# Zero-widened expert operands, turned slice products and a new copy order in a five-stage audio tower

## The chip, the cores and the metric

The kernel runs on one core of a Trainium2 chip: TensorE (PE in the profile), VectorE (DVE), ScalarE (ACT), GpSimd (POOL) and SyncE (SP), each with a queue of its own. The metric is the device time of one execution in microseconds, lower is better.

## What is computed

The input is 16 sequences of 2048 x 16; 255 patches of 256 numbers each make 255 tokens of 64 features (padded to 256, two tiles of 128 rows). Then four residual blocks follow, each after a layer norm. Shortened from the reference, the three that the change touches:

```python
# slice block
slice_weights = softmax((x_mid @ W_slice + b_slice) / temp)        # 8 heads, 64 slices
slice_token = einsum('bhnc,bhng->bhgc', fx_mid, slice_weights)
slice_token = slice_token / (slice_weights.sum(axis=2)[..., None] + 1e-05)
attn = softmax(q @ k.T * SCALE)                                    # over the slices
out_x = einsum('bhgc,bhng->bhnc', attn @ v, slice_weights)
h = h + (out_x @ W_out + b_out)
# window block: windows of 64 tokens, 8 heads of 8
h = h + (softmax(q @ k.T * SCALE + rel_bias[rel_idx]) @ v @ w_proj + b_proj)
# expert block: 2 of 8 experts, probabilities renormalised
h = h + tokens + sum(combine[e] * (gelu(tokens @ w1[e] + b1[e]) @ w2[e] + b2[e]))
```

## The kernel before, in words

Five stages run one after the other, each a block in which all engines walk over the 16 sequences: tokens with convolution and q/k/v, the first attention, the slice stage (lines 1022 to 1320, from about 523 us), the window stage (1323 to 1581, from about 743 us) and the expert stage (1583 to 1809, from about 896 us to the end). In each stage every engine has a function `step(b, u, there)`, whose order of calls is the order of its queue; `pipeline` (line 364) calls it for b with `there(k)` saying whether sequence b + k exists, so one step works on several sequences at different depths. `after(engine, name, b)` waits until `name` has been signalled for sequence b; with a last argument of n it waits for sequence b - n, which frees a buffer. Engines run their own queues strictly in order.

Slice stage. PE step: x transpose (1064), scores (1117), logits (1071), weight transposes (1081) and slice products (1087), attention transposes (1126), attended products (1134), slice transposes (1097), output rows (1142), mix (1104) and value-output products (1108). The slice products hold the weights of two heads (128 columns) stationary and move 65 columns (64 features and a column of ones, whose product is the sum of the weights), 16 records for a sequence. DVE divides by that sum (1260 to 1262), PE transposes the result, ACT copies it to `stT` (1200). POOL multiplies the weights by their inverse sum (1214), which DVE makes (1249 to 1252). The normalised x comes from 381 and 384, the value-output copy from 1268, the output bias from 1292.

Window stage. PE step: scores (1387), q/k (1375) and values (1377), head transposes (1419), x transpose (1366), attention transposes (1396), output rows (1425), head products (1408). DVE adds the relative bias (1532), takes the maximum (1536), sums (1542, 1543), then copies q to `Qw` (1512), scales the heads (1550), copies the values to `Vd` (1524), normalises x (381, 384) and adds the rows (1556, 1559). ACT copies K (1457) and the transposes and takes the Exp (1475); POOL spreads K over heads to `Kd` (1486) and subtracts the maximum (1491).

Expert stage. PE step: transposes of the combine weights (1645), hidden products (1652), x transpose (1629), spread products (1660), output rows (1669) with the bias b2 (1672), logits (1636). The combine weights are held as three bf16 parts of 8 experts, so `cTh`, `expand` and `b2_parts` have 24 rows, and the matmuls 1660 and 1672 read 24 rows; every other matmul in the loops of the three stages reads 128 rows. DVE ranks (1736 to 1742), weights (1773), normalises (381, 384, 1727), adds rows (1779) and chooses (1751 to 1762). The last two stages begin with 16 filler matmuls (220).

## Time and profile before

| what | value |
|---|---|
| median of 3 runs (lowest, highest) | 1033.95 us (1032.94, 1035.11) |
| the profiled execution | 1037.84 us, of which its span is 1036.1 |
| busy PE, DVE, ACT, POOL | 790.9, 776.0, 525.7, 112.8 us |
| mean granted TensorE clock | 0.857 of 2.4 GHz |

The profile is one execution of the program, and its span reaches from the first to the last instruction. PE and DVE are each busy three quarters of it, so the share alone names no bound; the stages have to be read one by one.

### The profile page before, as it was taken

The page shows a single profiled execution, that of the slowest core. Times are in us where ns is not written, and L with a number is a line of the kernel's source. Part 1 is how long each engine was busy: PE and PEld are TensorE (multiplying, and loading weights), DVE is VectorE, ACT ScalarE, POOL GpSimd, SP SyncE. Part 2 cuts the span into 40 slices and gives each one's busy share as a digit, 9 for nine tenths or more (in the row PEclk, how much of TensorE's full clock was granted, in tenths as well). Part 3 has the DMA queues.
Part 4 walks back from the last instruction along what each step waited for, and adds up shares of the span by engine and source line. Part 5 has one row for each costly group of instructions (what it writes and reads, how often), then busy time and mean ns, then how long its engine had stood idle before and what let it go on. Part 6 is the DMA issues. An engine that isn't in the chain of part 4 may idle for free. (4 is left out here: it accounts for less than half of the span.)

```text
span 1036.1 us, 18652 instructions
## 1 busy us (share of the span) xinstructions
PE 790.9 (76%) x5658; PEld 648.8 (63%) x5670; DVE 776.0 (75%) x2476; ACT 525.7 (51%) x1196; POOL 112.8 (11%) x96
## 2 busy tenths in 40 slices
PE   8888536766767677676448899998678787599997
PEld 5776435656766667665327777777445565477776
DVE  5777667989988999873558888888378888556563
ACT  2555377888988899874014333334133343233222
POOL 2111000000000000000001121111054444000000
PEclk8999867988898988988569999999789898778777
DMA  4313000000000000000000000000000000000001
GB/s 138 112 37 153 6 5 3 7 7 7 5 5 5 8 7 6 3 6 1 1 1 1 1 0 0 0 0 1 1 1 0 0 0 2 0 1 1 0 0 41
DMA packets 54328, 14.86 MB, mean 14 GB/s; under 512 B 51088, under 2 KB 53264, under 8 KB 53392
## 3 DMA queue, kind: packets, MB, share of 16 engines
q1 hardware_dynamic: 54288, 14.37, 5.7%
q8 instruction: 20, 0.33, 0.1%
q14 instruction: 20, 0.16, 0.1%
HBM read 6.89 MB, written 1.05 MB: 8 GB/s over the span
## 5 line engine op out<-in xcount | busy, mean ns | idle before, releaser
L717 PE MATMUL psum<-QK,Qd 128*128 (+12 forms) x512 | 100.6, 355 | 57.0 <-DVE top L878 54.8
L717 PEld LDWEIGHTS psum<-QK,Qd 128*128 128x128 f32 x512 | 95.1, 234 | 68.3 <-DVE top L878 41.8
L745 PE MATMUL psum<-PT,Vm 128*128 128x128 f32 (+1 forms) x512 | 101.1, 352 | 9.3 <-issue 7.1
L1214 POOL TENSOR_TENSOR Wn<-Wn,winv 128x1024 f32<-128x1024 f32 x16 | 32.0, 2002 | 574.9 <-DVE winv L1252 574.9
L790 ACT ACTIVATE Ex<-S,top 128x256 f32<-128x256 f32 (+15 forms) x256 | 81.9, 396 | 23.5 <-DVE top L878 23.4
L878 DVE CUSTOM_DVE_ANT_0 S<-psum,causal 128x256 f32<-128x256 f32 (+15 forms) x256 | 61.4, 296 | 42.5 <-PE psum L717 37.0
L745 PEld LDWEIGHTS psum<-PT,Vm 128*128 128x128 f32 x512 | 80.9, 207 | 16.0 <-issue 10.2
L800 ACT ACTIVATE Ex<-Ex,scale 128x256 f32<-128x256 f32 (+15 forms) x256 | 78.1, 398 | 11.3 <-DVE Ex L897 11.3
L887 DVE TENSOR_TENSOR_SCAN Ex<-tables_sb,Ex 128x2176 f32<-128x2176 f32 x16 | 75.0, 4685 | 5.4 <-ACT Ex L790 5.4
L729 PE MATMUL psum<-W,S 128*128 128x128 f32 x384 | 58.8, 314 | 5.3 <-ACT PT L833 2.9
L729 PEld LDWEIGHTS psum<-W,S 128*128 128x128 f32 x384 | 53.7, 167 | 7.1 <-issue 3.1
L220 PE MATMUL psum<-fill_x,fill_w 128*128 128x512 bf16 x140 | 49.5, 436 | 9.5 <-PEq L179 7.3
L1387 PE MATMUL psum<-Kd,Qw 128*128 128x512 f32 x64 | 42.7, 803 | 17.7 <-DVE Qw L1512 11.3
L755 PE MATMUL psum<-out_wb,oT 128*128 128x64 f32 x64 | 13.6, 351 | 54.7 <-DVE oT L934 54.7
L833 ACT ACTIVATE PT<-psum 128x1024 f32<-128x1024 f32 x48 | 48.0, 1016 | 3.0 <-PE psum L729 2.6
L1652 PE MATMUL psum<-moe_xT,W 128*128 128x256 f32 x128 | 48.7, 551 | 0.0
L755 PEld LDWEIGHTS psum<-out_wb,oT 128*128 128x128 f32 x64 | 11.6, 256 | 57.8 <-issue 57.8
L905 DVE SCALAR_TENSOR_TENSOR Z<-Ex,S 128x1088 f32<-128x1088 f32 x32 | 39.7, 1278 | 4.1 <-ACT Ex L808 4.1
L1486 POOL TENSOR_TENSOR Kd<-Kw,W 128x1024 f32<-128x1024 f32 x16 | 30.5, 1909 | 92.5 <-ACT Kw L1457 92.5
L1652 PEld LDWEIGHTS psum<-moe_xT,W 128*128 128x128 f32 x128 | 35.3, 288 | 7.7
L908 DVE TENSOR_REDUCE least<-Z 128x68 f32<-128x1088 f32 x32 | 39.4, 1270 | 0.0
L1475 ACT ACTIVATE Aw<-Aw 128x1024 f32<-128x1024 f32 x16 | 16.9, 1056 | 43.0 <-POOL Aw L1491 43.0
(287 smaller groups left out, 1836.4 us busy)
## 6 DMA issues: line engine op xcount, KB each, us to landing
tables_sb<-tables SPq DMA_DIRECT2D x1, 2176.0 KB, 8.5
chunks<-x_chunks SPq DMA_DIRECT2D x16, 128.5 KB, 2.1
Qd<-S SPq DMA_DIRECT2D x2, 1024.0 KB, 4.9
Vm<-S SPq DMA_DIRECT2D x2, 1024.0 KB, 4.5
Qd<-QK SPq DMA_DIRECT2D x128, 8.0 KB
W<-weights SPq DMA_DIRECT2D x1, 1842.0 KB, 12.6
Vm<-V SPq DMA_DIRECT2D x32, 32.0 KB, 2.3
out<-h_all SPq DMA_DIRECT2D x1, 1024.0 KB, 3.9
```

Source lines behind the costliest of these rows:

```text
L220: nc.tensor.matmul(psum[:, bank, :], fill_w[:], fill_x[:], start=True, stop=True)
L717: last = t_.matmul(psum[:, (u * NB + n) % 2, at:at + SPAN[j]], Qd[:, u, j].rearrange("p h q -> p (h q)"), QK[:, bass.ds(b * ROWS, SPAN[j]) ...
L729: last = t_.transpose(psum[:, 2 + 2 * ((3 * u + c) % 2) + n // 4, (n % 4) * P:(n % 4 + 1) * P], S2[:, at:at + P], ident)
L745: last = t_.matmul(psum[:, 6 + u, kb * P:ROWS], vm[kb], mine, start=(h == 0 and kb == 0), stop=(h == H - 1 and kb == 0), skip_group_check= ...
L790: last = a.activation(Ex[:, u, OFF[j]:OFF[j] + SPAN[j]], S[:, u, OFF[j]:OFF[j] + SPAN[j]], ACT.Exp, bias=top1[:, u, k:k + 1], scale=-1.0)
L800: last = a.activation(at, at, ACT.Ln, scale=scale[:, u, k:k + 1])
L833: a.activation(mine, psum[:, bank:bank + 2, :], ACT.Copy if c == 2 else ACT.Exp, scale=1.0 if c == 2 else -1.0).then_inc(p_ready.sem, 1)
L878: last = v.tensor_tensor_reduce(S[:, u, OFF[j]:OFF[j] + SPAN[j]], psum[:, (u * NB + n) % 2, at:at + SPAN[j]], causal[:, 2 * P - SPAN[j]:], ...
L887: st.link(v.tensor_tensor_scan(Ex[:, u, 0:PACKED][:, ::-1], no_reset[:, ::-1], Ex[:, u, 0:PACKED][:, ::-1], 0.0, ALU.mult, ALU.add))
L905: st.step(v.scalar_tensor_tensor(Z[:, part], Y[:, u, part], 1e-5, S[:, u, part], ALU.max, ALU.mult))
L1387: last = t_.matmul(psum[:, SCORE_BANK + t, :], Qw[:, u, t].rearrange("p n q -> p (n q)"), Kd[:, u, t].rearrange("p h k -> p (h k)"), start ...
L1652: last = t_.matmul(psum[:, HIDDEN_BANK + c // 2, (c % 2) * ROWS:(c % 2 + 1) * ROWS], w("w1", P)[:, c * P:(c + 1) * P], xT[:, u], start=Tru ...
```

## The change

In the slice stage the products are turned: a tile of x (`xn`, widened from 65 to 128 columns, all ones from the 65th) is stationary and the weights of all 8 heads, 512 columns, move. The result lies transposed as it is wanted, with the sum of the weights on 64 further partitions. ACT makes the inverse as Exp(-Ln(sum + 1e-5)), DVE multiplies straight into `stT`, and ACT makes the row of ones. The slice transposes and `ST` are gone. The two products stand before and after the attended products; the x transpose moves two sequences ahead and behind the output rows. The copy of the value-output products moves from DVE to ACT, the output bias is added to `OW`, an eighth of it per head (the weights of a token sum to one in each of 8 heads), the DVE step has a new order, and the rows are measured one sequence later.

In the window stage the copies to `Qw` and `Vd` move from DVE to ACT, the values' PSUM tile moves to the bank of the output rows, the x tile gets a bank of its own, the projection bias becomes a row of a 128-row `proj_w` against a row of ones, the head transposes go ahead of q/k/v, and the order on DVE and ACT changes.

In the expert stage `b2_parts`, `cTh` and `expand` have 128 rows, which POOL clears once; rows 24 to 127 stay zero, so the results are the same. The matmuls 1660 and 1672 then read 128 rows.

```diff
-xn = sb(ctx, "ffn_xn", [P, 2, TT, D1])
+xn = sb(ctx, "ffn_xn", [P, 2, TT, P])
...
-slice_inv, row_stat = sb(ctx, "slice_inv", [P, 2, HP]), sb(ctx, "row_stat", [P, 2, HP])
-ST = sb(ctx, "ST", [P, 2, HP, D1])
+row_stat = sb(ctx, "row_stat", [P, 2, HP])
+slice_inv = sb(ctx, "slice_inv", [D, 2, H * G])
+out_b = sb(ctx, "ffn_out_b", [P, D])
...
             after(pe, "wn", b)
-            after(pe, "stT_sb", b, 1)
+            after(pe, "wT_sb", b, 1)
...
-            after(pe, "mixT_sb", b, 1)
-            for hp in range(HP):
-                for t in range(TT):
-                    last = t_.matmul(psum[:, SLICE_BANK, hp * D1:(hp + 1) * D1],
-                                     Wn[:, u, t, 2 * hp:2 * hp + 2, :].rearrange("p h g -> p (h g)"),
-                                     xn[:, u, t, :], start=(t == 0), stop=(t == TT - 1))
-            last.then_inc(at["slices"].sem, 1)
-
-        def transpose_slices(b, u):
-            after(pe, "slices_sb", b)
-            after(pe, "wT_sb", b)
-            wait_apart(pe)
-            for hp in range(HP):
-                last = t_.transpose(psum[0:D1, ST_BANK, hp * P:(hp + 1) * P], ST[:, u, hp, :], ident)
-            last.then_inc(at["stT"].sem, 1)
+
+        def slices(b, u, t):
+            if t == 0:
+                after(pe, "mixT_sb", b, 1)
+                after(pe, "wn", b)
+            done = t_.matmul(psum[:, SLICE_BANK, :], xn[:, u, t, :], Wn[:, u, t].rearrange("p h g -> p (h g)"),
+                             start=(t == 0), stop=(t == TT - 1))
+            if t == TT - 1:
+                done.then_inc(at["slices"].sem, 1)
...
         def mix(b, u):
             after(pe, "stT_sb", b)
+            after(pe, "stT_one", b)
+            after(pe, "wT_sb", b)
             wait_apart(pe)
...
-            if there(1):
-                transpose_x(b + 1, 1 - u)
             if there(-1):
                 scores(b - 1, 1 - u)
             if there(1):
                 logits(b + 1, 1 - u)
             if there(0):
-                slices(b, u)
+                transpose_weights(b, u)
             if there(-1):
                 transpose_attention(b - 1, 1 - u)
+            if there(0):
+                slices(b, u, 0)
             if there(-1):
                 attended(b - 1, 1 - u)
             if there(0):
-                transpose_slices(b, u)
+                slices(b, u, 1)
             if there(-1):
                 rows_out(b - 1, 1 - u)
+            if there(2):
+                transpose_x(b + 2, u)
             if there(0):
                 mix(b, u)
...
+                after(act, "slices", b)
+                after(act, "stT_sb", b, 2)
+                a.activation(slice_inv[:, u], psum[D:P, SLICE_BANK, :], ACT.Ln,
+                             bias=small_eps[D:P, 0:1]).then_inc(at["slice_log"].sem, 1)
+                after(act, "slice_log", b)
+                a.activation(slice_inv[:, u], slice_inv[:, u], ACT.Exp, scale=-1.0).then_inc(at["slice_inv"].sem, 1)
+                after(act, "slice_inv", b)
                 after(act, "scores", b, 2)
-                a.activation(stT[0:D1, u].rearrange("p h g -> p (h g)"), psum[0:D1, ST_BANK, :],
-                             ACT.Copy).then_inc(at["stT_sb"].sem, 1)
+                a.activation(stT[D:D1, u].rearrange("p h g -> p (h g)"), slice_inv[0:1, u], ACT.Identity,
+                             bias=1.0, scale=-1e-5).then_inc(at["stT_one"].sem, 1)
...
+            if there(0):
+                after(act, "vo", b)
+                after(act, "ow", b, 2)
+                a.activation(VO[0:G, u].rearrange("p h g -> p (h g)"), psum[0:G, VO_BANK, :],
+                             ACT.Copy).then_inc(at["vo_sb"].sem, 1)
...
-            sl = psum[:, SLICE_BANK, 0:HP * D1].rearrange("p (h d) -> p h d", h=HP)
-            st.link(v.tensor_scalar(slice_inv[:, u], sl[:, :, D], 1e-5, None, ALU.add))
-            st.link(v.reciprocal(slice_inv[:, u], slice_inv[:, u]))
-            v.tensor_tensor(ST[:, u], sl, bcast(slice_inv[:, u, :, None], [P, HP, D1]),
-                            ALU.mult).then_inc(at["slices_sb"].sem, 1)
...
+            after(dve, "slice_inv", b)
+            after(dve, "scores", b, 2)
+            v.tensor_tensor(stT[0:D, u].rearrange("p h g -> p (h g)"), psum[0:D, SLICE_BANK, :], slice_inv[:, u],
+                            ALU.mult).then_inc(at["stT_sb"].sem, 1)
...
+            v.tensor_tensor(OW[:, u], psum[:, SCORE_BANK, 0:HP * D].rearrange("p (h g) -> p h g", h=HP),
+                            bcast(out_b[:, None, :], [P, HP, D]), ALU.add).then_inc(at["ow_sb"].sem, 1)
 
...
-            st = Steps(dve, row_steps, 1, b)
-            st.link(v.tensor_tensor(seq_rows(h_all, b), seq_rows(h_all, b),
-                                    bcast(w("fout_b")[:, None, :], [P, TT, D]), ALU.add))
             after(dve, "rows", b)
...
+                measured(b - 2, u)
+            if there(2):
+                normalised(b + 2, u)
             if there(0):
                 slice_means(b, u)
-            if there(-1):
-                keep_ow(b - 1, 1 - u)
             if there(1):
                 weight_sums(b + 1, 1 - u)
-            if there(2):
-                normalised(b + 2, u)
             if there(-1):
                 added(b - 1, 1 - u)
-            if there(-1):
-                measured(b - 1, 1 - u)
-            if there(0):
-                keep_vo(b, u)
-        pipeline(dve, step, 2, 1)
+        pipeline(dve, step, 2, 2)
...
-                last = t_.matmul(psum[:, V_BANK, t * D:(t + 1) * D],
+            if outputs_there:
+                after(pe, "oT_sb", b, 3)
+            for t in range(TT):
+                last = t_.matmul(psum[:, ROW_BANK, V_AT + t * D:V_AT + (t + 1) * D],
...
+        def transpose_heads(b, u, values_there):
             after(pe, "heads_sb", b)
+            if values_there:
+                after(pe, "v_sb", b + 2)
...
-                                 w("a_proj", P), start=True, stop=True)
+                                 proj_w[:], start=True, stop=True)
...
+            if there(-2):
+                transpose_heads(b - 2, u, there(0))
             if there(1):
-                qkv(b + 1, 1 - u)
-            if there(-2):
-                transpose_heads(b - 2, u)
+                qkv(b + 1, 1 - u, there(-2))
+            if there(-1):
+                transpose_attention(b - 1, 1 - u)
             if there(2):
-                transpose_x(b + 2, u, there(-2))
-            if there(-1):
-                transpose_attention(b - 1, 1 - u)
+                transpose_x(b + 2, u)
             if there(-2):
                 rows_out(b - 2, u)
             if there(-1):
-                heads(b - 1, 1 - u, there(2))
-        fill(V_BANK, 16)
-        pe.wait_ge(ready, 1)
+                heads(b - 1, 1 - u)
+        fill(X_BANK, 16)
+        pe.wait_ge(ready, 3)
...
+        def keep_q(b, u):
+            after(act, "scores", b, 2)
+            for odd in range(2):
+                last = a.activation(Qw[odd * D:(odd + 1) * D, u, :, odd, :], psum[0:D, QK_BANK, 0:ROWS]
+                                    .rearrange("p (t n k) -> p t n k", t=TT, n=2)[:, :, odd, :],
+                                    ACT.Copy, scale=DK ** -0.5)
+            last.then_inc(at["q_sb"].sem, 1)
+
+        def keep_v(b, u, outputs_there):
+            after(act, "heads", b, 2)
+            if outputs_there:
+                after(act, "h_added", b, 3)
+            for odd in range(2):
+                vals = psum[odd * WS:(odd + 1) * WS, ROW_BANK, V_AT:V_AT + TT * D].rearrange(
+                    "p (t h s d) -> p t h (s d)", t=TT, h=HP, s=2)
+                for half in range(2):
+                    mine = slice(half * DK, (half + 1) * DK)
+                    last = a.activation(Vd[half * WS:(half + 1) * WS, u, odd::2, :, mine], vals[:, :, :, mine], ACT.Copy)
+            last.then_inc(at["v_sb"].sem, 1)
+
+        act.wait_ge(ready, 3)
...
         def step(b, u, there):
+            if there(-2):
+                after(act, "oT", b - 2)
+                after(act, "rows", b - 2, 2)
+                a.activation(OnT[0:D, u], psum[0:D, ROW_BANK, 0:ROWS], ACT.Copy).then_inc(at["oT_sb"].sem, 1)
...
+            if there(1):
+                keep_q(b + 1, 1 - u)
+                keep_v(b + 1, 1 - u, there(-2))
...
+        v.memset(OnT[D:D + 1], 1.0).then_inc(ready, 1)
+        v.tensor_copy(proj_w[0:D], w("a_proj"))
+        v.tensor_copy(proj_w[D:D + 1], w("a_proj_b")[D:D + 1]).then_inc(ready, 1)
...
-            st = Steps(dve, row_steps, 1, b)
-            st.link(v.tensor_tensor(seq_rows(h_all, b), seq_rows(h_all, b),
-                                    bcast(w("a_proj_b")[:, None, :], [P, TT, D]), ALU.add))
             after(dve, "rows", b)
...
-            if there(1):
-                keep_q(b + 1, 1 - u)
-            if there(-1):
-                scaled_heads(b - 1, 1 - u)
-            if there(1):
-                keep_v(b + 1, 1 - u)
-            if there(3):
-                normalised(b + 3, 1 - u)
             if there(-2):
                 added(b - 2, u)
                 measured(b - 2, u)
+            if there(-1):
+                scaled_heads(b - 1, 1 - u)
+            if there(3):
+                normalised(b + 3, 1 - u)
...
 b2_rest, b2_high, b2_half = (sb(ctx, n, [CE, D]) for n in ("b2_rest", "b2_high", "b2_half"))
-cTh = sb(ctx, "cTh", [CE, 2, ROWS], BF16)
-expand = sb(ctx, "expand_sb", [CE, EP * P], BF16)
+cTh = sb(ctx, "cTh", [P, 2, ROWS], BF16)
+expand = sb(ctx, "expand_sb", [P, EP * P], BF16)
 Hd = sb(ctx, "Hd", [P, 2, EP, ROWS])
 X_BANK, LOGIT_BANK, C_BANK, SPREAD_BANK, HIDDEN_BANK, ROW_BANK = 0, 1, 2, 3, 5, 7
 names = ["xn", "xT", "xT_sb", "logits", "ranked", "led", "chosen", "cT", "cT_sb", "hidden", "gelu",
          "spread", "weighted", "rows", "h_added"]
...
+                a.activation(cTh[0:CE, u], psum[0:CE, C_BANK, 0:ROWS], ACT.Copy).then_inc(at["cT_sb"].sem, 1)
...
+        act.wait_ge(ready, 1)
         pipeline(act, step, AHEAD, BEHIND)
+
+    @block.gpsimd
+    def _(pool):
+        nc.gpsimd.memset(b2_parts[:], 0.0)
+        nc.gpsimd.memset(expand[:], 0.0)
+        nc.gpsimd.memset(cTh[:], 0.0).then_inc(widened, 1)
...
+        dve.wait_ge(widened, 1)
```

## Rows read from the trace of the kernel before

**Rows 1.** Windows: stretch, length, busy PE, PEld, DVE, ACT, POOL (instructions), clock, DMA.

```profile
560.00:716.00 156.00, 140.65 (x1502) 117.12 (x1503) 137.09 (x309) 59.91 (x90) 25.00 (x13) 1.00 0.00 0
764.00:884.00 120.00, 97.04 (x851) 72.51 (x849) 103.82 (x272) 46.70 (x84) 53.94 (x29) 0.90 0.00 1
915.00:1018.00 103.00, 98.78 (x567) 77.41 (x566) 62.43 (x301) 32.84 (x97) 0.00 (x0) 0.79 0.00 0
842.60:845.80 3.20, 3.20 (x5) 1.34 (x4) 2.53 (x13) 0.61 (x1) 0.00 (x0) 0.50 0.00 0
```

**Rows 2.** Timeline, PE, one slice-stage sequence: start, duration, line, tiles, [idle before <-releaser].

```profile
705.61 1.11 PE L1104 MATMUL psum<-stT,mix_w 128*65 128x64 f32 x16
...
708.71 1.98 PE L1071 MATMUL psum<-logit_w,ffn_xT 128*128 128x512 f32 x4
...
711.40 1.90 PE L1087 MATMUL psum<-ffn_xn,Wn 128*128 128x65 f32 x16
713.13 0.60 PE L1126 MATMUL psum<-W,A 128*64 128x128 f32 x4
714.51 0.69 PE L1134 MATMUL psum<-VO,aT 128*64 128x64 f32 x16 [0.77 <-ACT aT L1192]
715.64 0.62 PE L1097 MATMUL psum<-W,ST 128*65 128x128 f32 x4 [0.45 <-DVE ST L1262]
...
717.84 0.87 PE L1104 MATMUL psum<-stT,mix_w 128*65 128x64 f32 x12
```

**Rows 3.** Source view of L384: minimum/median/maximum ns, first and last start.

```profile
L384 DVE TENSOR_TENSOR ffn_xn<-ffn_xn,rstd x16: 293/1774/1894, 523.5 to 705.9; 128x128 f32<-128x128 f32 x16
L384 DVE TENSOR_TENSOR win_xn<-win_xn,rstd x16: 291/292/293, 746.4 to 861.6; 128x128 f32<-128x128 f32 x16
```

**Rows 4.** Groups by line, 501 to 1036 us: busy us, mean ns, idle before.

```profile
L1486 POOL TENSOR_TENSOR Kd<-Kw,W 128x1024 f32<-128x1024 f32 x16 | 30.5, 1909 | 92.5 <-ACT Kw L1457 92.5
...
L1524 DVE COPY Vd<-psum 64x64 f32<-64x64 f32 x64 | 14.1, 220 | 0.7
...
L1268 DVE COPY VO<-psum 64x512 f32<-64x512 f32 x16 | 10.9, 683 | 1.0 <-PE psum L1108 1.0
...
L1200 ACT ACTIVATE stT<-psum 65x512 f32<-65x512 f32 x16 | 9.5, 593 | 9.1 <-PE psum L1097 9.1
```

**Rows 5.** Timeline, PE, one window-stage sequence.

```profile
833.54 1.96 PE L1387 MATMUL psum<-Kd,Qw 128*128 128x512 f32 x4
...
838.96 1.42 PE L1408 MATMUL psum<-Vd,AwT 128*64 128x16 f32 x32 [0.72 <-ACT AwT L1471]
842.20 0.92 PE L1387 MATMUL psum<-Kd,Qw 128*128 128x512 f32 x1 [1.82 <-DVE Qw L1512]
```

**Rows 6.** Timeline, PE, expert stage, steady part and end.

```profile
917.96 0.38 PE L1629 MATMUL psum<-W,moe_xn 128*64 128x128 f32 x2
...
948.64 0.38 PE L1629 MATMUL psum<-W,moe_xn 128*64 128x128 f32 x2
...
952.62 1.89 PE L1652 MATMUL psum<-moe_xT,W 128*128 128x256 f32 x8
955.78 0.38 PE L1629 MATMUL psum<-W,moe_xn 128*64 128x128 f32 x2 [1.27 <-DVE moe_xn L384]
...
1010.23 0.38 PE L1629 MATMUL psum<-W,moe_xn 128*64 128x128 f32 x2
...
1019.84 3.47 PE L1652 MATMUL psum<-moe_xT,W 128*128 128x256 f32 x8
...
1026.82 1.94 PE L1669 MATMUL psum<-W,Hd 128*128 128x64 f32 x8 [0.47 <-DVE h_all L1779]
```

**Rows 7.** Timeline, ACT, end of first attention; source view of L1715.

```profile
480.21 0.38 ACT L813 ACTIVATE inv<-psum 64x256 f32<-64x256 f32 x1 [8.05 <-PE psum L745]
480.63 0.42 ACT L815 ACTIVATE inv<-inv 64x256 f32<-64x256 f32 x1
...
L1715 ACT ACT_TABLE_LOAD  x1: 1283/1283/1283, 897.4 to 897.4; - x1
```

More of the change, by code:

```diff
@@ L1175, in step @@
                         x, y = 1 - u, 1 - u
-                        if there(1):
-                            after(act, "xT", b + 1)
-                            after(act, "logits", b + 1, 2)
-                            a.activation(xT[0:D, x], psum[0:D, X_BANK, 0:ROWS], ACT.Copy).then_inc(at["xT_sb"].sem, 1)
                         if there(-1):
@@ L1182, in step @@
                             a.activation(A[:, y], A[:, y], ACT.Exp).then_inc(at["sc_exped"].sem, 1)
+                        if there(-1):
+                            after(act, "aT", b - 1)
+                            after(act, "ow", b - 1, 2)
+                            a.activation(aT[0:G, y].rearrange("p h g -> p (h g)"), psum[0:G, ROW_BANK, :],
+                                         ACT.Copy).then_inc(at["aT_sb"].sem, 1)
                         if there(0):
@@ L1459, in step @@
                             last.then_inc(at["k_sb"].sem, 1)
-                        if there(-2):
-                            after(act, "oT", b - 2)
-                            after(act, "rows", b - 2, 2)
-                            a.activation(OnT[0:D, u], psum[0:D, ROW_BANK, 0:ROWS], ACT.Copy).then_inc(at["oT_sb"].sem, 1)
-                        if there(2):
-                            after(act, "xT", b + 2)
-                            after(act, "qkv", b + 2, 2)
-                            a.activation(xT[0:D, u], psum[0:D, X_BANK, X_AT:X_AT + ROWS], ACT.Copy).then_inc(at["xT_sb"].sem, 1)
                         if there(-1):
@@ L1472, in step @@
                                          psum[:, AT_BANK:AT_BANK + 2, :], ACT.Copy).then_inc(at["aT_sb"].sem, 1)
+                        if there(2):
+                            after(act, "xT", b + 2)
+                            after(act, "qkv", b + 2, 2)
+                            a.activation(xT[0:D, u], psum[0:D, X_BANK, 0:ROWS], ACT.Copy).then_inc(at["xT_sb"].sem, 1)
+                        if there(1):
+                            keep_q(b + 1, 1 - u)
+                            keep_v(b + 1, 1 - u, there(-2))
                         if there(0):
@@ L1506, in normalised @@
                         normed(dve, 1, xn[:, u], b, at["xn"].sem)
-                    def keep_q(b, u):
-                        after(dve, "qkv", b)
-                        after(dve, "scores", b, 2)
-                        for odd in range(2):
-                            last = v.tensor_scalar(Qw[odd * D:(odd + 1) * D, u, :, odd, :], psum[0:D, QK_BANK, 0:ROWS]
-                                                   .rearrange("p (t n k) -> p t n k", t=TT, n=2)[:, :, odd, :],
-                                                   DK ** -0.5, None, ALU.mult)
-                        last.then_inc(at["q_sb"].sem, 1)
-                    def keep_v(b, u):
-                        after(dve, "heads", b, 2)
-                        for odd in range(2):
-                            vals = psum[odd * WS:(odd + 1) * WS, V_BANK, 0:TT * D].rearrange(
-                                "p (t h s d) -> p t h (s d)", t=TT, h=HP, s=2)
-                            for half in range(2):
-                                mine = slice(half * DK, (half + 1) * DK)
-                                last = v.tensor_copy(Vd[half * WS:(half + 1) * WS, u, odd::2, :, mine], vals[:, :, :, mine])
-                        last.then_inc(at["v_sb"].sem, 1)
                     def biased(b, u):
```

72 lines of the change are left out of this document (31 added, 41 removed).

## Prediction, made before the changed kernel was run

> **What bounds the kernel now.** The change touches only the last three stages, so I first cut the trace there with the busy time by stretch [rows 1]. The reader is to see that each middle stretch has another limit. In the slice stage (560 to 716 us, 13 sequences) the clock is granted in full, PE is busy 140.65 of 156 us and DVE 137.09. In the window stage (764 to 884 us) PE is busy 81% and DVE 87%, with the clock at 0.90. In the expert stage (915 to 1018 us) PE is busy 98.78 of 103 us, yet the granted clock averages 0.79: TensorE spends four tenths of the time at 1.2 GHz instead of 2.4, although it has hardly stopped. Second I read the timeline of one sequence in each stage, PE alone [rows 2, 5, 6], for what ends each gap of PE. Third came the groups by line [rows 3, 4], for the price of each operation that is added or removed. The chain that ended last covers only the last few matmuls and was not used.
>
> **Slice stage, now.** One sequence takes 12.23 us of PE (705.61 to 717.84), start to start [rows 2]: mix, value-output products, one x transpose and scores 3.10; logits and weight transposes 2.69; slice products 1.73; attention transposes 1.38, of which 0.77 is a wait for ACT's copy; attended products 1.13, of which 0.45 is a wait for DVE's slice means; slice transposes and output rows 2.20. PE is the bound, with 1.22 us of holes.
>
> **Slice stage, after.** The slice products become two products of 512 moving columns, the shape of the two logit products (four records, 1.98 us, of which 708.71 to 710.53, 1.82, is the slot, by the same timeline). They take 1.82 where 1.73 stood. They are put one before and one after the attended products, so the first (0.9) covers the 0.77 and the second the 0.45. The holes also show a latency of some 0.15 each that vanishes when something is queued. The four slice transposes (0.46) go. Slots: 3.10 + 2.69 + 1.82 + 0.45 + 0.62 + 1.74 = 10.42. New is the wait of mix for its operand. After the last slice product come, in a chain, Ln and Exp of 64x512 on ACT, and the product of 64x512 on DVE. The rows for 512 columns say 0.59 on ACT (the copy of L1200) and 0.68 on DVE (the copy of L1268) [rows 4]; with hand-overs 0.2 + 0.6 + 0.6 + 0.7 + 0.2 = 2.3, and some 0.3 more where the Exp of the next sequence's weights stands ahead on ACT. Output rows and the x transpose cover 2.05. I take 0.5 as the wait; bounds 0.25 (no queueing) and 1.3 (a full Exp of 1.06 us ahead). The row of ones on ACT (one partition, 512 columns, 0.6) runs beside DVE's product. Period 10.9, bounds 10.7 and 11.7: 1.33 less for 14 sequences is 18.6, and 19 with the ends.
> DVE must not take over. It now carries 137.09 / 13 = 10.5 us a sequence. Removed: the copy of VO 0.68; the bias addition 0.28; and the stall of L384, whose median is 1.77 us in this stage and 0.29 in the next [rows 3]; in the timeline it ends only when POOL's product of 2.0 us has ended, so 1.4 us of it is POOL's. That POOL product now starts after the weight sums, which are moved behind the normalisation; what runs beside it then reads PSUM (added rows, attention's maximum and subtraction). The three slice-mean steps are short (130 to 260 columns each) and are replaced by the one of 0.68, which I count as no change. DVE falls to 10.5 - 0.68 - 0.28 - 1.4 = 8.1 of 10.9. ACT rises from 59.91 / 13 = 4.6 to 6.4 (VO 0.59, Ln, Exp and ones 1.8, less 0.59 for stT). A queue behind ACT's new waits: the x copy, the mixT copy and the VO copy of the same sequence; x is wanted a step later, mixT and VO after mix, so nobody is late. The measurement of the rows moves one sequence later and costs nothing. The output bias, added to OW in an addition of 0.43 in place of a copy of 0.42, is free. Set-up: the ones columns and the bias scaling, about 0.3 us on DVE's path, a loss.
>
> **Window stage, now.** POOL works twice a sequence, so its 29 operations in 120 us are 14.5 sequences of 8.28 us [rows 1]. In the sequence from 833.54 to 842.20 PE reaches the head products at +5.42, ends them at +6.84 and stands 1.82 us for Qw, which DVE makes behind its bias, maximum and sums [rows 5]. DVE carries 103.82 / 14.5 = 7.2 a sequence [rows 1].
>
> **Window stage, after.** DVE loses four copies of Vd at 0.22 [rows 4], two of twice the size for Qw, about 0.55, and the bias addition of some 0.3 with the wait of 0.15 behind it: 7.2 - 1.9 = 5.3. ACT goes from 46.70 / 14.5 = 3.2 to 4.7. Qw is then made while PE runs head products. What is late next is PE's own round: scores to head products 5.42, less about 0.2 as the x transpose moves into the wait for AwT, plus 1.36 for the head products: 6.6. The second round is scores, two transposes, q/k/v, Kw, and POOL's Kd of 1.91: 1.8 + 0.3 + 1.0 + 0.6 + 1.91 + 0.5 of hand-overs = 6.1 (L1486 [rows 4]), just below. I take 6.9, as hand-overs at the loop's edge and a fall of the clock now and then remain: 15 x 1.38 = 20.7, and I take 20 us. Bounds: 6.6 gives 25; if the Exp of the scores, now behind six small ACT operations (1.4 us) and their wait for h_added, is fully exposed, 7.6 and 10. Against exposure: this Exp waits for POOL's subtraction anyway. The folded bias (row of ones in OnT, proj_w of 128 rows) costs a few DVE set-up operations of 0.1 to 0.5 us, beside the 16 filler matmuls. The new waits of PE (v_sb before head transposes, oT_sb before values) come from values moving to the output bank; both are made a step earlier.
>
> **Expert stage.** The period averages (1010.23 - 917.96) / 12 = 7.69 us; in the stretch at full clock from 948.64 to 955.78 it is 7.14, and 1.27 of that is a wait for DVE's normalised rows [rows 6]. So 7.14, not PE's 5.87, is what a full clock gives: DVE's ranking, weighting and normalisation close the round. A steady clock saves 12 x 0.55 = 6.6. In the tail the hidden products at 1019.84 took 3.47 against 1.89, and the two groups of 1026.82 and after 1.94 each against 1.10: 3.3. The start gives about 1. Together 10.9; I take 9.5, as a low spell or two may stay. Does the widening keep the clock up? What the rows show: the slice stage, with 10% of PE idle and 128 rows read by every matmul, never leaves 2.4 GHz; the expert stage, with 4% idle, leaves it every few us, and it alone has matmuls that read 24 rows (10 a sequence). In the window stage the clock is at half from 842.6 [rows 1], right after PE had stood 1.82 us [rows 5], so there a fall has a hole before it. So the 24-row matmuls look like idle time to the clock gate. Bounds 0 and 11. The widened operands cost no column, hence no time at a given clock; three POOL memsets (about 1 us) delay DVE's preparation of b2, and ACT now waits for it before its first x copy; before, the preparation ended 2 us ahead of the last of the 16 filler matmuls, behind which that copy's operand stands anyway.
> The Trainium skill ("TensorE: Matmul & The Clock Gate", Part 1) says that the gate sets the clock by how busy PE has been. By that rule an engine busy 96% should be warm, and zeros, which add no busy time, change nothing. The trace speaks against this reading, with 98.78 of 103 us busy at 0.79; it is the first rival.
>
> **The sum.** 19 + 20 + 9.5 - 0.3 = 48 us. The profiled execution took 1037.84 us (span 1036.1); the median of the runs is 1033.95, 3.9 lower, and all the savings are in steady loops, so I subtract from the median: 986 us.
>
> **Rivals.** (a) The zeros do nothing for the clock: 986 + 9.5 = 995.5. For it: the link of rows read and clock rests on comparing stages that differ in more. Against: the comparison of stages above [rows 1]. Chance 0.12. (b) The wait that takes the place of the removed ones in the slice stage is the long one: Ln, Exp and the DVE product with 1.3 us exposed, or DVE late to them behind less_top; period 11.7, saving 8 + 1 instead of 19: 996. For it: the chain is 2.3 us against a cover of 2.05. Against: ACT has 4 us of slack. Chance 0.08. (c) ACT's queue is the bound of the window stage, at 7.6: 996. Chance 0.07. (d) Slower: Ln stands in the slice loop for the first time, between Exps. If each change of function there brings a table load of 1.28 us [rows 7], three on the chain of Ln, Exp and ones make 3.84: period 10.9 + 3.84 = 14.7, 16 x (14.7 - 12.23) = +40, against -29.5 elsewhere: +10, 1044. It decides from 48 / 16 = 3.0 us a sequence, so from the third load on; with two the kernel still gains some 10. Against: in the first attention Ln and Exp stand 0.04 us apart [rows 7], with no load between, and the trace shows loads only where the program asks for them by hand, at the start and here. Chance 0.02.
> The same skill ("ScalarE: Activation LUTs", What ACT_TABLE_LOAD costs) prices a switch at about 2.66 us with its drain; by it, two loads would be enough for (d), an estimate that no run here shows.
>
> **How the numbers follow.** The forecast has 0.71, and the range goes from 976 (both loops at their lower bounds, clock always up) to 1001 ((a) to (c) and a half of another). Some tenth lies outside. A change of 0.2% (2 us) is about what a measurement can tell here. Faster 0.97, same 0.01, slower 0.02, nearly all of it (d).
>
> **What would show it.** Slice stage: starts of mix 10.9 us apart, DVE busy near 75%, no long L384, the wait of mix below 0.8. Window: scores 6.9 apart, no wait of PE for Qw, DVE about 77% busy. Experts: granted clock above 0.95 between 30 and 110 us of the stage, period 7.14, PE waiting for moe_xn in each period; if the clock stays near 0.79, the step on rows is wrong. Table loads still two. I am wrong altogether if a stage's period does not fall while its bounding engine got less work.

## The result, and the profile after

| | before | after |
|---|---|---|
| median of the runs, us (4 each) | 1034.47 | 970.43 (970.24 to 971.75) |
| ratio, 95% interval | | 0.939 (0.937 to 0.940) |
| span of the profiled execution, us | 1036.1 | 968.6 |
| slice stage, us | 241.8 | 219.7 |
| window stage, us | 153.7 | 132.7 |
| expert stage with the final store, us | 140.1 | 119.3 |

A stage is counted from its first statistics operation (DVE, L203) to the next stage's. The three differences are 22.1, 21.0 and 20.8 us, 63.9 in all; the medians differ by 64.0. The forecast had 19, 20 and 9.5 (less 0.3), so two stages came near their forecast and the third gained twice as much. 970.4 us lies 5.6 us below the range. The stages ahead of the three were 3.6 us shorter in this execution, with the same code.

The windows of the changed kernel's steady stretches, with the columns of [rows 1]:

```profile
560.00:690.00 130.00, 124.11 (x1219) 90.96 (x1219) 99.29 (x239) 76.89 (x120) 22.82 (x12) 1.00 0.00 0
752.00:836.00 84.00, 75.72 (x710) 55.65 (x708) 73.50 (x157) 56.48 (x146) 45.19 (x24) 1.00 0.00 0
875.00:950.00 75.00, 60.36 (x499) 53.39 (x498) 54.09 (x256) 28.33 (x84) 0.00 (x0) 1.00 0.00 0
```

The clock is full in all three. In the expert stage PE is now busy 80% of the time at 1.00, where it was busy 96% at 0.79.

One slice-stage sequence, PE's timeline (answers to [rows 2]):

```profile
604.90 1.13 PE L1101 MATMUL psum<-stT,mix_w 128*65 128x64 f32 x16 [0.49 <-DVE stT L1269]
...
610.67 1.02 PE L1090 MATMUL psum<-Wn,ffn_xn 128*128 128x512 f32 x2
611.62 0.69 PE L1131 MATMUL psum<-VO,aT 128*64 128x64 f32 x16
612.24 1.13 PE L1090 MATMUL psum<-Wn,ffn_xn 128*128 128x512 f32 x2
613.20 1.89 PE L1139 MATMUL psum<-OW,WT 128*128 128x64 f32 x16
614.93 0.38 PE L1065 MATMUL psum<-W,ffn_xn 128*64 128x128 f32 x2
615.80 1.13 PE L1101 MATMUL psum<-stT,mix_w 128*65 128x64 f32 x16 [0.49 <-DVE stT L1269]
```

Start to start 10.90 us; both old waits are covered, and the new wait of mix is 0.49. The source views of L384 (answers to [rows 3]) and of L163, and the two table loads by line:

```profile
L384 DVE TENSOR_TENSOR ffn_xn<-ffn_xn,rstd x16: 291/291/293, 520.3 to 679.7; 128x128 f32<-128x128 f32 x16
L384 DVE TENSOR_TENSOR win_xn<-win_xn,rstd x16: 291/292/1871, 721.9 to 819.7; 128x128 f32<-128x128 f32 x16
...
L163 DVE COPY moments<-ffn_small x16: 170/170/170, 559.1 to 716.1; 128x4 f32 x12, 128x4 f32<-128x4 f32 x4
L163 DVE COPY moments<-win_small x16: 170/698/847, 750.8 to 848.8; 128x4 f32 x10, 128x4 f32<-128x4 f32 x6
...
L568 ACT ACT_TABLE_LOAD x1 | 1.3, 1283 | 0.7 <-PEq L1900 0.7
L1717 ACT ACT_TABLE_LOAD x1 | 1.3, 1283 | 0.7 <-PEq L179 0.7
```

The window stage, PE's timeline (answers to [rows 5]):

```profile
782.84 1.42 PE L1405 MATMUL psum<-Vd,AwT 128*64 128x16 f32 x32 [0.50 <-ACT AwT L1488]
784.19 1.98 PE L1386 MATMUL psum<-Kd,Qw 128*128 128x512 f32 x4
```

The scores follow the head products with no wait for Qw; the period in this stretch is 6.80 us, from scores to scores.

The expert stage, PE's timeline (answers to [rows 6]):

```profile
908.70 0.38 PE L1631 MATMUL psum<-W,moe_xn 128*64 128x128 f32 x2 [1.23 <-DVE moe_xn L384]
908.91 0.60 PE L1662 MATMUL psum<-cTh,expand_sb 128*128 128x256 bf16 x4
909.35 1.00 PE L1671 MATMUL psum<-W,Hd 128*128 128x64 f32 x8
910.19 0.25 PE L1674 MATMUL psum<-b_parts,cTh 128*128 128x64 bf16 x3
910.28 1.08 PE L1671 MATMUL psum<-W,Hd 128*128 128x64 f32 x8
911.20 0.25 PE L1674 MATMUL psum<-b_parts,cTh 128*128 128x64 bf16 x3
911.28 0.59 PE L1638 MATMUL psum<-W,moe_xT 128*128 128x8 f32 x4
911.73 0.38 PE L1647 MATMUL psum<-W,Cs 128*24 128x128 f32 x2
911.95 1.89 PE L1654 MATMUL psum<-moe_xT,W 128*128 128x256 f32 x8
915.10 0.27 PE L1631 MATMUL psum<-W,moe_xn 128*64 128x128 f32 x1 [1.26 <-DVE moe_xn L384]
```

The period is 6.40, not 7.14. The wait for the normalised rows is what it was (1.26 and 1.27). What shrank is the way from the x transpose (L1631) to the hidden products (L1654): 911.95 - 908.70 = 3.25 us, where [rows 6] has 952.62 - 948.64 = 3.98 at the same clock.

### The profile page after: what moved, and what is told of

It reads as the page before. It is cut to its first block and busy times, and to the rows that moved or that the text cites. A ratio compares the mean times of both kernels' runs of the same rounds, so it can differ in the third digit from the quotient of the medians.

```text
span 968.6 us, 18121 instructions
## 1 busy us (share of the span) xinstructions
PE 736.0 (76%) x5402; PEld 595.2 (61%) x5414; DVE 717.5 (74%) x2305; ACT 575.6 (59%) x1340; POOL 112.0 (12%) x99
## 5 line engine op out<-in xcount | busy, mean ns | idle before, releaser
L833 ACT ACTIVATE PT<-psum 128x1024 f32<-128x1024 f32 x48 | 47.8, 1015 | 2.8 <-PE psum L729 2.4
L897 DVE SCALAR_TENSOR_TENSOR Ex<-Ex,tables_sb 128x2176 f32<-128x2176 f32 x16 | 38.6, 2410 | 0.0
L1386 PE MATMUL psum<-Kd,Qw 128*128 128x512 f32 x64 | 33.9, 655 | 5.0 <-POOL Kd L1510 5.0
L1139 PEld LDWEIGHTS psum<-OW,WT 128*128 128x128 f32 x256 | 32.6, 200 | 7.9 <-DVE OW L1290 5.6
L921 DVE TENSOR_SCALAR S<-Z,top 128x16 f32<-128x16 f32 (+2 forms) x192 | 36.7, 270 | 0.1
```

The costliest lines, as they stand in the source:

```text
L833: a.activation(mine, psum[:, bank:bank + 2, :], ACT.Copy if c == 2 else ACT.Exp, scale=1.0 if c == 2 else -1.0).then_inc(p_ready.sem, 1)
L897: v.scalar_tensor_tensor(Y[:, u], Y[:, u], 1e-20, distance, ALU.max, ALU.mult).then_inc(y_ready1.sem, 1)
```

## The experiments

The expert stage gained 20.8 us where 9.5 were forecast, and at a full clock its period is 6.40 us where 7.14 was forecast. Two theories for the part that was not forecast. A: the widening holds the clock and saves time besides; at a full clock, each time that TensorE goes from a product that reads 24 rows to one that reads 128, or back, it loses some 0.1 us, because the next weight load does not start ahead; there are six such changes a sequence. B: only the clock differs, and 24-row operands would have a period of 6.40 us too if it were full. Before ran at 1034.5 to 1036.9 us beside the different runs, so ratios stand beside the times; after has 0.9386.

**e1, the 24 rows back.** In the kernel after, the expert stage of before: `cTh`, `expand` and `b2_parts` have 24 partitions again, without the memsets.

> The kernel after, with the expert stage of before (24-row operands). Both theories take its expert stage back to 140 us with the granted clock falling to half in every second stretch or so: 970.4 + 20.8 = 991 us (988 to 994). If it stays under 980, part of the 20.8 us that the stage lost belongs to what the stages ahead of it leave behind, not to the widening.

993.88 us, ratio 0.959. The expert stage takes 144.0 us in its profile; the two other stages stay at 219.7 and 132.8. So the widening is worth 21 to 25 us, all inside its stage.

**e2 and e9, 24 rows with zeros multiplied in PE's wait.** Both are e1 with products of zeros added ahead of the wait for the normalised rows. The edit of e9; e2 has `range(4)`:

```diff
                     def transpose_x(b, u):
-                        after(pe, "xn", b)
                         after(pe, "xT_sb", b, 1)
+                        for _ in range(8):
+                            t_.matmul(psum[:, X_BANK, 256:512], fill_w[:], fill_x[:, 0:256], start=True, stop=True)
+                        after(pe, "xn", b)
```

> As e1 (24-row operands), but TensorE multiplies zeros (four 128-row, 256-column bf16 products per sequence into an unused half of the bank of the turned rows) while it waits for the normalised rows, so that it is busier and the clock stays up. Theory A, two savings (the widening holds the clock, and besides lets TensorE load weights ahead of the product it is working on, which it does not do between a 24-row and a 128-row product): the clock is full, the period stays 7.1 us, expert stage 131 us, 982 us. Theory B, the clock alone: period 6.4 us, 971 us. If the clock still falls, the time stays near 991 and the two are not told apart.

> As e2, whose clock was full over 37 us (period 7.04 to 7.11 us there) and then fell again, with eight instead of four products of zeros while TensorE waits (0.87 of its 1.2 us). Theory A (0.10 us at each of six changes of row count): the clock is full from the first sequences to the last, the period 7.1 us at 24 rows, 970.4 + 15 x 0.7 = 981 us. Theory B (clock alone): 6.4 us and 971 us, which e2's first sequences already speak against. If the clock falls all the same, 985 to 993 us, and then zeros of another kind than busy time are what counts.

e2: 992.71 us; its clock was full to 905 us and then fell as in e1, so its time says nothing, but its sequences at full clock are 7.04 to 7.11 us long. e9: median 991.76 us, which is a miss, since the clock fell twice and at the end; one of its runs took 978.92. Its period at full clock is 7.04 and 7.10 in turn. The same stretch of five kernels, columns of [rows 1], each window on its own kernel's span. e1:

```profile
880.00:940.00 60.00, 57.51 (x312) 45.75 (x312) 32.70 (x159) 16.62 (x49) 0.00 (x0) 0.73 0.00 0
```

e9:

```profile
880.00:940.00 60.00, 57.68 (x412) 46.33 (x411) 38.38 (x183) 19.03 (x56) 0.00 (x0) 0.96 0.00 0
```

e5 (64 rows, below):

```profile
880.00:940.00 60.00, 54.98 (x334) 43.01 (x333) 36.59 (x174) 18.99 (x56) 0.00 (x0) 0.84 0.00 0
```

e3 (128 rows for the spreading products only, below):

```profile
880.00:940.00 60.00, 49.36 (x373) 41.93 (x371) 40.30 (x193) 20.96 (x62) 0.00 (x0) 1.00 0.00 0
```

after:

```profile
880.00:940.00 60.00, 48.17 (x388) 42.30 (x386) 43.71 (x208) 21.93 (x65) 0.00 (x0) 1.00 0.00 0
```

With the kernel's own products unchanged, the granted clock goes from 0.73 (24 rows) over 0.84 (64) to 1.00 (128). PE is equally busy in e1 and e9, at 0.73 and 0.96: zeros as separate 128-row products lift the clock too. The kernel with the least busy PE has the full clock; since a low clock itself lengthens busy time, the fairer pair is a sequence at full clock, where PE is busy 5.87 of 7.14 us with 24 rows [rows 6] and 5.1 of 6.4 with 128 (60.36 of 75 above), and it is the first that loses its clock. This pair alone does not rule out that PE's idle time sets the clock: about 0.7 of the 5.87 us are the gaps of the six changes (below), which the busy time counts as work. The runs e3 and e4 do.

**e3 and e4, one half of the widening each.** e3 reads `cTh[0:CE]` and `b2_parts[0:CE]` in the bias products, e4 reads `expand[0:CE]` and `cTh[0:CE]` in the spreading products:

```diff
-                                last = t_.matmul(psum[:, ROW_BANK, t * D:(t + 1) * D], cTh[:, u, t * P:(t + 1) * P],
-                                                 b2_parts[:, part, :], start=False, stop=(part == PARTS_OF_C - 1))
+                                last = t_.matmul(psum[:, ROW_BANK, t * D:(t + 1) * D], cTh[0:CE, u, t * P:(t + 1) * P],
+                                                 b2_parts[0:CE, part, :], start=False, stop=(part == PARTS_OF_C - 1))
```

> The kernel after, with only the spreading product 128 rows deep; the six products of the second bias go back to 24 rows. Theory A: four of the six changes between 24-row and 128-row products per sequence are back, the clock holds or nearly: period 6.8 to 6.9 us, 978 us. Theory B: no loss at a full clock, period 6.4, 971 us; if the clock falls in part, anything up to 991.

> The kernel after, with only the six products of the second bias 128 rows deep; the four spreading products go back to 24 rows. Theory A: two of the six changes are back and two thirds of the saving is kept where the clock is full (period 6.6 us), but the clock falls in part since the spreading products have most of the columns: 975 to 985 us. Theory B: the clock decides alone, 6.4 us a sequence where it is full.

e3: 977.95 us, ratio 0.944; the clock never fell between 868 and 970 us, and the period is 6.82 (PE's timeline, three x transposes 13.64 us apart):

```profile
899.65 0.38 PE L1631 MATMUL psum<-W,moe_xn 128*64 128x128 f32 x2 [1.23 <-DVE moe_xn L384]
...
913.29 0.38 PE L1631 MATMUL psum<-W,moe_xn 128*64 128x128 f32 x2 [1.23 <-DVE moe_xn L384]
```

Same clock as after, four changes of row count more, 0.43 us more: 0.11 each, and theory B is out. e4: 988.38 us (978.41 to 990.57); the period is 6.66 to 6.70 where the clock is full (two changes, 0.14 each), but the clock falls four times between 867 and 962 us. The time is above what was expected, and the clock is the reason: the spreading products have 1024 of the 1408 columns, and back at 24 rows they let it fall.

The two runs also separate rows from gaps. e3 has four changes a sequence and 1.00 from 867 to 970 us; e4 has two and 0.79 from 867 to 962. With the gaps taken off, PE works some 5.1 of 6.82 us in e3 and 5.1 of 6.68 in e4 (estimates from the periods, PE's wait of 1.25 and the gaps), so the run with more idle time kept its clock. What differs the other way is how many columns are read by 24-row products: 384 in e3, 1024 in e4.

**e5, 64 rows.** As e3 and e4 together, with `[0:D]` (64) for `[0:CE]`.

> The kernel after, with spreading and second-bias products 64 rows deep instead of 128. If any difference in rows costs the 0.10 us (theory A as it stands), all six changes are back: period 7.1 us where the clock is full, 982 us if it holds and up to 990 if it falls. If half of the rows is enough for the load to run ahead, the period is 6.4 us where the clock is full and the time is 971 us (978 if the clock falls now and then).

986.99 us, ratio 0.950; full-clock periods 7.04 to 7.15. So 64 rows beside 128 cost as much as 24 do.

**e13, the same 24-row products in fewer groups.** On e9, shortened; `bias(t)` issues the three bias products of row tile t:

```diff
+                        bias(0)
                         for t in range(TT):
                             for c in range(EP):
                                 t_.matmul(psum[:, ROW_BANK, t * D:(t + 1) * D], Hd[:, u, c, t * P:(t + 1) * P],
-                                          w("w2")[:, c * D:(c + 1) * D], start=(c == 0), stop=False)
-                            for part in range(PARTS_OF_C):
-                                ...
+                                          w("w2")[:, c * D:(c + 1) * D], start=(t == 1 and c == 0), stop=(t == 0 and c == EP - 1))
+                        last = bias(1)
```

> As e9 (24 rows, zeros while TensorE waits), with the same products in another order: the three bias products of the first tile stand right behind the spreading products, ahead of the second-layer products, so that 24-row products form two groups a sequence instead of three. Theory A (each change of row count costs 0.10 us, two for each group): period at full clock 6.8 to 6.9 us instead of 7.07. Theory C (the ten 24-row products are slow by themselves): 7.07 us as in e9.

983.75 us; the period at full clock is 6.80 and 6.86 in turn. The clock was full from 885 to 963 us, and below it at the start and the end of the stage. e9, with the same products and zeros, lost it at 933; one profile of each does not show whether the changes weigh on the clock too. The weight loads (PEld) of e9 and of e13, one sequence each, show where the 0.24 us are. e9:

```profile
910.61 0.14 PEld L1633 LDWEIGHTS psum<-W,moe_xn 128*64 128x64 f32 x2 [0.55 <-issue]
910.95 0.33 PEld L1664 LDWEIGHTS psum<-cTh,expand_sb 24*128 24x128 bf16 x4 [0.20 <-issue]
911.48 0.97 PEld L1673 LDWEIGHTS psum<-W,Hd 128*128 128x128 f32 x8 [0.21 <-issue]
912.52 0.14 PEld L1676 LDWEIGHTS psum<-b_parts,cTh 24*128 24x128 bf16 x3
912.71 0.97 PEld L1673 LDWEIGHTS psum<-W,Hd 128*128 128x128 f32 x8
```

e13:

```profile
910.10 0.33 PEld L1664 LDWEIGHTS psum<-cTh,expand_sb 24*128 24x128 bf16 x4 [0.20 <-issue]
910.45 0.23 PEld L1673 LDWEIGHTS psum<-b_parts,cTh 24*128 24x128 bf16 x3
910.73 1.86 PEld L1680 LDWEIGHTS psum<-W,Hd 128*128 128x128 f32 x16
```

after:

```profile
908.81 0.42 PEld L1662 LDWEIGHTS psum<-cTh,expand_sb 128*128 128x128 bf16 x4
909.24 0.97 PEld L1671 LDWEIGHTS psum<-W,Hd 128*128 128x128 f32 x8
910.08 0.24 PEld L1674 LDWEIGHTS psum<-b_parts,cTh 128*128 128x128 bf16 x3
```

After: the load of L1671 starts at 909.24 and its product at 909.35; the load ran 0.11 ahead of it. In e9 the load of L1673 starts at 911.48, 0.21 after the last load of 24 rows, and its product at 911.49: it waited until the 24-row products were through. In e13, between spreading and bias products, both of 24 rows, no gap stands. So the price is that of the change, not of the narrow product. Full-clock periods by changes per sequence are 6.39 (none), 6.68 (two, e4), 6.82 and 6.83 (four, e3 and e13) and 7.07 (six, e9): 0.14 us each in e4 and 0.11 in the others.

**e14, the old window stage with zeros in PE's wait for Qw.** The window stage of before in the kernel after, with six products of 256 columns ahead of the wait for `q_sb`.

> The kernel after with the window stage of before, in which TensorE multiplies zeros (six products of 256 columns) while it waits for the queries, so that the clock holds. It splits the 21 us which the window stage lost. If VectorE's load and TensorE's wait for it made them, as the prediction has it, the period stays near 8 us at a full clock: stage 147 to 152 us, 985 to 990 us. If most was lost to the clock's falls, the period is 7.2 us, VectorE's own load: stage 138 to 141 us, 976 to 979 us.

990.09 us, window stage 152.5 us, each just above the upper edge of the first expectation (152 and 990). From 769.86 to 794.21, from q/k/v products to q/k/v products, three sequences take 8.1 us each under a full clock:

```profile
769.86:794.21 24.35, 20.24 (x193) 15.52 (x192) 21.47 (x60) 9.82 (x18) 11.43 (x6) 1.00 0.00 0
```

PE still waits 0.38 to 1.12 us for Qw there. So the old stage was slow by its round over DVE and PE: by estimate, 15 x (8.1 - 6.8) = 19.5 us of the 21 are there at a full clock. The clock still fell now and then in this stage, so its own share, at most 1 or 2 us, was not measured by itself.

**e7, the two query copies back on DVE.** `keep_q` of before, behind `sums`, the rest as in after.

> The kernel after, with the two query copies of the window stage back on VectorE (values stay on ScalarE). If TensorE's own round bounds the stage (the prediction's step), VectorE's two copies of 0.3 us fit its idle time or nearly: period 6.8 to 6.9 us, 970 to 973 us. If VectorE bounds it already, the copies come on top: period 7.3 to 7.4 us, 978 to 980 us.

975.07 us, ratio 0.940; window stage 136.9 us; the period is 7.07 and 7.24 in turn. Between the two expectations: 0.36 of the 0.58 us came through. DVE has 73.50 of 84 us in the window above and so only some 0.85 us a sequence to spare.

**e8, the slice stage's normalisation behind the weight sums.**

```diff
-                        if there(2):
-                            normalised(b + 2, u)
                         if there(0):
                             slice_means(b, u)
                         if there(1):
                             weight_sums(b + 1, 1 - u)
+                        if there(2):
+                            normalised(b + 2, u)
```

> The kernel after, with the slice stage's normalisation of the sequence two ahead back behind the weight sums, where GpSimd's 1.9 us product has just begun. If that product holds VectorE's second step as in the kernel before (1.4 us), the attention behind it is 0.7 to 1.4 us late, with TensorE's turning of the attention next: period 11.6 us or so, 977 to 990 us. If it is hidden by VectorE's 1.0 us wait for the scores, the time stays within 3 us of 970.4.

1057.68 us, ratio 1.020: slower than the kernel before. The slice stage takes 310.4 us, the period is 17.06. DVE and PE, one sequence:

```profile
608.80 1.20 DVE L1260 TENSOR_REDUCE winv<-Wn 128x16 f32<-128x1024 f32 x1
...
610.99 1.77 DVE L384 TENSOR_TENSOR ffn_xn<-ffn_xn,rstd 128x128 f32<-128x128 f32 x1
612.68 0.28 DVE L1295 TENSOR_TENSOR h_all<-h_all,psum 128x128 f32 x1
617.90 0.42 DVE L1277 TENSOR_REDUCE row_stat<-psum 128x4 f32<-128x256 f32 x1 [4.95 <-PE psum L1114]
```

```profile
612.90 0.60 PE L1065 MATMUL psum<-W,ffn_xn 128*64 128x128 f32 x2 [4.59 <-DVE ffn_xn L384]
613.30 1.96 PE L1101 MATMUL psum<-stT,mix_w 128*65 128x64 f32 x16
```

Both expectations were wrong by far. The stall of L384 is back (1.77 us from 610.99, while POOL's product runs from 610.58 for 2.03 us), but that is the small part. PE's new queue has the x transpose of two sequences ahead in front of mix, so mix, the scores and all that DVE's attention waits for now stand behind the normalisation; DVE then idles 4.95 us for the scores, the clock averages 0.79 over 560 to 690 us, and the whole round is serial. The new DVE order and the new PE order are one edit: half of it costs 87 us against the whole.

**e10, e11, e12, one stage of the change each in the kernel before.**

> The kernel before with only the slice stage of after. If the stages add up as the profile has them: 1034.5 - 22 = 1012 us (1010 to 1015), period 10.90 us, the window and expert stages as in the kernel before. If stages hand time over to each other (the clock that a stage inherits, the moments of the last sequences), up to 5 us off that.

> The kernel before with only the window stage of after: 1034.5 - 21 = 1013.5 us (1011 to 1017), period 6.8 us.

> The kernel before with only the expert stage of after (128 rows). The profile says 1034.5 - 20.8 = 1013.7 us; from e1 (23.5 us lost by the way back) 1011 us. Period 6.4 us with the clock up from the second or third sequence on. The prediction had 1025 us.

Against 1036.79 us beside them: 1020.02 (-16.8), 1016.37 (-20.4) and 1011.71 (-25.1), together 62.3 of the 64 us, each with an interval of some 3 to 4 us. e10 is a miss: 1010 to 1015 us were expected, or 5 us off that, and 1020.02 came. e11 and e12 came as expected. In their profiles the new stages take 219.4, 132.5 and 118.9 us, the same as in after. The unchanged ones do not hold still: in e10 the slice stage gave 22 us, but the old window and expert stages behind it took 156.9 and 144.3 instead of 153.7 and 140.1, which is 7 of the 22 us. In e11 the old expert stage took 146.5 us. The stages that vary are those whose clock rises and falls.

**e6, a faster version.** In the expert stage of after, `normalised(b + 3, 1 - u)` stands between `choose` and `ranked` instead of behind `weighted`. There DVE waited 0.96 us for the logits in the kernel after:

```profile
912.05 0.25 DVE L1745 MAX8 top<-psum 128x8 f32<-128x8 f32 x2 [0.96 <-PE psum L1638]
```

> The kernel after, with VectorE's normalisation of the sequence three ahead put in front of the ranking instead of behind the weighting (it fits the 0.96 us in which VectorE waits for the router's logits). Theory of the ring: TensorE's 1.23 us wait for the normalised rows goes, VectorE (5.4 us of work a sequence) or TensorE (5.2 us) bounds at 5.5 to 5.9 us instead of 6.4: 970.4 minus 13 periods of 0.5 to 0.9 us = 959 to 964 us. Rival: the wait only moves (the weighting waits for gelu or the spread rows as long as before): period 6.3 us or more, 968 to 971 us.

958.27 us (956.66 to 959.37, 5 runs), ratio 0.924 (0.922 to 0.925): 1.3% faster than after by the times, 1.6% by the ratios. The expert stage takes 106.0 us and the period is 5.46. The wait for `moe_xn` is gone; what is left is 0.33 us for the weighting:

```profile
906.43 0.38 PE L1631 MATMUL psum<-W,moe_xn 128*64 128x128 f32 x2
907.14 0.60 PE L1662 MATMUL psum<-cTh,expand_sb 128*128 128x256 bf16 x4 [0.33 <-DVE Hd L1782]
```

DVE now has no gap above 0.2 us in this sequence and bounds the stage.

## Where the prediction was right and where it was wrong

**Slice stage: right in the loop.** Period 10.9 forecast and measured, wait of mix 0.5 and 0.49, L384 back to 0.29 us in all 16, DVE 99.29 / 130 = 76% against "near 75%", ACT 6.4 us a sequence (76.89 of 130 us, by 10.9) as forecast. Rival (b), a wait of 1.3, did not happen. The stage gained 3 us more than the 19 of the sum, and that before its first mix: it starts 42.6 us after the stage's start and started 46.3 us after it before. What the prediction passed over is how much hangs on the new place of the normalisation: it counted the 1.4 us stall, which PE would not have felt; e8 shows that PE's new order depends on it.

**Window stage: right in size, and e14 and e7 bear out the reason.** Period 6.9 forecast, 6.80 measured, no wait for Qw, rival (c) out. DVE's load was forecast at 5.3 us (77%); it is 73.50 / 84 x 6.80 = 5.95 (87%). Part of the difference is L163: its median in this stage was 0.17 us before and is 0.70 now. The margin was thinner than forecast.

**Expert stage: the clock right, the period wrong.** The clock rises to 1.00 and rival (a) is out: with the same columns, more rows read keep the clock up (e1, e5, e3). The rule weighed there, of the Trainium skill ("TensorE: Matmul & The Clock Gate", Part 1), that the gate goes by how busy PE has been, does not agree with this trace if busy is read as the profile's busy time: 57.51 of 60 us at 0.73, 48.17 of 60 at 1.00. Nor does it with the gaps of the changes taken off, by e3 and e4.
The step that failed is "So 7.14, not PE's 5.87, is what a full clock gives: DVE's ranking, weighting and normalisation close the round", with its premise "The widened operands cost no column, hence no time at a given clock". The period at full clock is 6.40. Two mistakes lie in it. One: the operands cost no column, but narrow ones cost 0.11 us at each change to and from 128 rows, six times, 0.7 us (e3, e4, e13). The weight loads of the kernel before (PEld), in the very sequence that [rows 6] quotes, were not read in the prediction, and they show it:

```profile
949.49 0.97 PEld L1669 LDWEIGHTS psum<-W,Hd 128*128 128x128 f32 x8 [0.21 <-issue]
950.53 0.14 PEld L1672 LDWEIGHTS psum<-b_parts,cTh 24*128 24x128 bf16 x3
950.72 0.97 PEld L1669 LDWEIGHTS psum<-W,Hd 128*128 128x128 f32 x8
```

The first load of L1669 starts 0.21 us after the last 24-row load has ended, and the two groups of output rows start 1.23 us apart, where after has 0.93 (909.35 to 910.28). The other mistake: the round which DVE closes also runs through PE: DVE normalises, PE transposes, spreads, makes the output rows and the logits, DVE ranks. PE's wait of 1.27 us in it was taken as room on PE's side, but all of PE's work between the normalised rows and the logits is on the round. Taking 0.7 us from there shortens the round by 0.7 and leaves the wait as it was (1.26). By e9 against after this is 15 x 0.68 = 10.2 us, and 20.8 - 10.2 = 10.6 is left to the clock, where 9.5 was forecast with 11 as bound; this remainder was not measured by itself.
The Trainium skill states a drain that bears on this: "Changing tiling mode (not just tile) drains the TensorE" ("TensorEngine Tiling (Array Packing)", Key Properties; the modes with 32, 64 and 128 rows are listed under Available Configurations). If a product of 24 rows counts as one of the 32-row mode, which no run here shows by itself, the runs agree, with about 0.11 us a change: 24 rows beside 128 (e9, 7.07 us), 64 beside 128 (e5, 7.04 to 7.15), and no gap between two kinds of 24-row product (e13). The prediction did not weigh that rule.

**Slower, rival (d): out.** The whole trace has two table loads, as before; Ln, Exp and the row of ones follow one another without one.

**The sum.** The error, 64.0 - 48 = 16 us, is 10.2 of changes of row count, 1.1 of clock (by remainder), 3 ahead of the slice stage's loop and 1 in the window stage, which makes 15.3; the rest is set-up and the spread of the runs.

## What to carry to other kernels

A product with few rows among full ones can cost more than its columns (here 0.11 us at each change, and the full clock): pad its operands with zeros to the rows of its neighbours, or, where that is not possible, put the narrow products side by side (e13, 0.24 us a sequence for an order of products alone). When two engines' orders are changed together, price each half alone: one half of the slice stage's new order made the kernel slower than it was. A wait for another engine does not mean room on the waiting one; follow the round to its start, then look for the other engine's own idle slot and move the released step there (e6, 12 us for one moved block).

## What had not been expected of the hardware

- A change between 24-row (or 64-row) and 128-row products costs 0.11 us: the next weight load starts with its product instead of 0.11 us ahead. Few columns do not cost this: the load of L1647, which is 24 columns wide and 128 rows deep, starts at 911.62, 0.11 ahead of its product at 911.73.
- The granted clock of one stage from 880 to 940 us, with the same columns, was 0.73, 0.84 and 1.00 for 24, 64 and 128 rows in 10 of the 42 products that the timeline has for a sequence. The added rows hold zeros.
- A copy of four columns between two SBUF tiles (L163) takes 0.17 us alone and 0.70 (median) in the new window stage, where it comes to stand beside POOL's work. The one that starts at 784.68 takes 0.79 and ends at 785.47; POOL's subtraction, from 783.54 and 1.90 long, ends at 785.44. The one from 757.54 takes 0.74 and ends at 758.28, POOL's at 758.25. It is held as L384 was in the old slice stage.
